# Graph layer in a two-batch pipeline: another order of the matrix units, with the side work moved to fit it

## The chip, the cores and the metric

One core of a Trainium2 chip. The metric is the device time of one execution of the program, in microseconds; the kernel before took 594.27 us (median of three runs, 592.4 to 595.8).

## What is computed

For each of B = 8 batches, with x of 2048 x 64 and a matrix W (adj) of 2048 x 2048, all float32:

```
Ws  = 0.5 * (W + W^T)
A   = sigmoid(U @ U.T)              # the same for all batches, U is 2048 x 16
K   = Ws * A
d   = rsqrt(max(K.sum(axis=-1), 1e-12))
y   = w_scale * (d_i * K_ij * d_j) @ x
out = layernorm(x + y, axis=-1)
```

## The kernel before, in words

**Units and chunks.** K is symmetric, so only S = (W + W^T) * A of the upper triangle is made. The 2048 rows are cut into four super blocks of 512; a unit (I, J) is the block of rows I and columns J, with I <= J: ten units (UNITS, L49), six off the diagonal and four on it. A unit has four chunks (k = 0 to 3) of 128 rows; a chunk is 512 columns wide, on the diagonal 512, 384, 256 and 128. Chunks are taken in pairs, 20 pairs a batch ("m0" to "m19"). S lies in s_store. The first DOUBLED units of the list have a place for each parity of the batch, the others one place.

**A batch takes three steps of the pipeline.** In step b, the engines build S of batch b, multiply S of batch p = b-1 with x, and normalise batch q = b-2. Steps 2 to 5 are a loop with two steps in its body (all_steps, L491); the others are unrolled.

**Building S.** SP loads W by 1 MB slots (a ring of four, W_SLOTS; an off-diagonal unit needs two loads, its mirror first, a diagonal unit one). TensorE turns the mirrored blocks into PSUM (turn_pair, L982; one of two double banks, "mirror"), VectorE adds the block of W to them (add_mirror, L660) and multiplies by A into s_store (times_a, L678). From there GpSimd adds the chunk to the column sums (colacc, L587 to L619; a chunk waits for the one before it) and ScalarE makes the row sums (sum_row, L850).

**Degrees.** At the end of a step TensorE adds up colacc over the partitions with a matrix of ones ("s0", sum_columns, L1011), ScalarE copies the result, TensorE turns it ("s1", L1031). VectorE adds the row sums, bounds and inverts (L681 to L697), ScalarE takes the root (L866), and VectorE scales x with half of it into x_scaled, even and odd super blocks apart (scale_x, L699). In the first step, the last three chunks don't go through GpSimd; TensorE adds them with the ones directly (PE_SUMS, L145 and L1023).

**Products.** y^T is summed in two PSUM banks. A unit (I, J) gives natural products (x of I with S, into J; L1077) and, off the diagonal and above it, back products (x of J with S turned, into I; L1085). For the latter TensorE turns blocks of S ("t0" to "t15", turn_group, L1054), ScalarE copies them to a ring of four slots (copy_back, L868), 30 tiles n a batch. Products stand in 16 groups of two halves ("g0" to "g31"), by STAGES (L58). Products into different halves of the partitions run side by side.

**Normalisation.** ScalarE copies y (L832), TensorE turns it ("y0", L1041), VectorE scales it into res (scale_y, L719). GpSimd adds x (residual, L562), VectorE takes the mean after pair MEAN_AT, GpSimd centres and squares (L570, L573), VectorE makes the variance after pair VARIANCE_AT (L729 to L735), ScalarE its root behind tile ROOT_AT (root_variance, L880), GpSimd multiplies (normalise, L577), ScalarE issues the store behind tile STORE_AT.

**What sets the order.** Each engine's queue is in program order. TensorE's is written out by hand, one string for each kind of step (ORDERS, L266; "a0" turns the next batch's pair 0). ScalarE walks through the same string: at each t it copies back that group's tiles and then makes the row sums of the pairs that are ready by then. GpSimd's side work stands ahead of the chunk after RESIDUAL_AT, CENTRE_AT and NORMALISE_AT (L592). VectorE goes pair by pair, with the side work at the pairs named in its step (L767). Before a unit's first product with A, VectorE waits until the S that it overwrites has been used (L668 to L676).

The lines that set the two waits which the text below comes back to:

```
if n == ROOT_AT and has(b, 2):          # ScalarE, behind the copy of tile n
    root_variance(q)
pool.wait_ge(s_ready, b * NC + c + 1)   # GpSimd, ahead of chunk c
pe.wait_ge(cols_added, cols_count(p, NCOL - len(direct)))   # TensorE, s0
```

Of the kernel before, what the change touches and what calls it, by code (L numbers as in the profile page):

```python
# [48 lines left out]
UNITS = [(0, 1), (2, 3), (0, 2), (1, 3), (0, 3), (0, 0), (2, 2), (1, 1), (3, 3), (1, 2)]  # L49
DOUBLED = 2  # L50
# [3 lines left out]
def both(*units):  # L54
# [3 lines left out]
STAGES = [both((0, 2)), both((1, 3)), both((0, 3)), both((0, 0), (2, 2)), both((1, 1), (3, 3)), both((1, 2)),  # L58
          [([(0, 1), (2, 3)], []), ([], [(0, 1), (2, 3)])]]
# [60 lines left out]
EARLY = 4  # L120
RING = [("pair", 0), ("pair", 1), ("y", 0)] + [("pair", m) for m in range(2, NP)]
# [8 lines left out]
def ring_before(what, n=0):  # L130
# [9 lines left out]
NCOL = sum(not (I == J and k == KB - 1) and not (k == 0 and FIRST_UNIT[J] == (I, J))  # L140
           for _, I, J, k, _, _ in CHUNKS) + sum(I == J for J, (I, _) in FIRST_UNIT.items())

PE_SUMS = [NC - 3, NC - 2, NC - 1]  # L145
assert all(CHUNKS[c][1] != CHUNKS[c][2] for c in PE_SUMS)
# [92 lines left out]
def first_odd(groups):  # L239
# [20 lines left out]
END_PAIR = 1  # L260
# [21 lines left out]
        t0 y0 t1 g0 g1 t2 g2 g3 t3 g4 g5 t4 g6 g7 t5 g8 g9 t6 g10 g11 t7 g12 g13 t8 g14 g15 g16 g17 t9 g18 g19
# [9 lines left out]
def propagate(nc, x, adj, U, w_scale, out):  # L292
    with ExitStack() as ctx:
# [27 lines left out]
        d_half = sbuf("d_half", [P, NT])  # L321
# [52 lines left out]
        s_ready = sem("s_ready")  # L374
        cols_added = sem("cols_added")
# [7 lines left out]
        d_halved = sem("d_halved")  # L383
# [6 lines left out]
        back_used = sem("back_used")  # L390
        y_copied = sem("y_copied")
# [160 lines left out]
        def _(pool):  # L552
# [26 lines left out]
            def step(b, parity):  # L579
# [9 lines left out]
                done = 0  # L589
                for c, (_, I, J, k, _, _) in enumerate(CHUNKS):  # L590
# [579 lines left out]
```

## Time and profile before

| | us |
|---|---|
| median of three runs | 594.27 |
| profiled execution, its own time | 592.3 |
| its span | 589.7 |
| TensorE busy | 499.8 (85%) |
| VectorE busy | 415.8 (71%) |
| ScalarE busy | 348.6 (59%) |
| GpSimd busy | 330.6 (56%) |
| mean granted clock of TensorE | 0.879 of full speed |

The span is the time from the first to the last instruction; the program's own time is 2.6 us longer. Busy time of TensorE counts matmuls, which run side by side and in a pipeline. In the rows, PE is TensorE, DVE VectorE, ACT ScalarE, POOL GpSimd; "L1077" is a line of the kernel before; a clock of 1.00 is 2.4 GHz, 0.50 is 1.2 GHz.

### The profile page before, as it was taken

The page shows a single profiled execution, that of the slowest core. Times are in us where ns is not written, and L with a number is a line of the kernel's source. Part 1 is how long each engine was busy: PE and PEld are TensorE (multiplying, and loading weights), DVE is VectorE, ACT ScalarE, POOL GpSimd, SP SyncE. Part 2 cuts the span into 40 slices and gives each one's busy share as a digit, 9 for nine tenths or more (in the row PEclk, how much of TensorE's full clock was granted, in tenths as well). Part 3 has the DMA queues.
Part 4 walks back from the last instruction along what each step waited for, and adds up shares of the span by engine and source line. Part 5 has one row for each costly group of instructions (what it writes and reads, how often), then busy time and mean ns, then how long its engine had stood idle before and what let it go on. Part 6 is the DMA issues. An engine that isn't in the chain of part 4 may idle for free.

```text
span 589.7 us, 16222 instructions
## 1 busy us (share of the span) xinstructions
PE 499.8 (85%) x5702; PEld 263.4 (45%) x5702; DVE 415.8 (71%) x776; ACT 348.6 (59%) x971; POOL 330.6 (56%) x296
## 2 busy tenths in 40 slices
PE   4999899958969695985969888797969896989983
PEld 4454445425435443543535444454535443534331
DVE  4788577778948796657867799497957797654023
ACT  4678646863557663672646743695647664684331
POOL 0575156564875579452795557663976569554100
PEclk9655799976979998995979979898979998899987
DMA  8799778985976989594795869788986989510101
GB/s 277 257 348 323 268 252 288 357 283 186 339 278 235 295 284 332 167 314 154 260 342 184 296 224 328 264 285 262 320 315 215 296 294 334 182 40 2 36 5 32
DMA packets 104993, 143.80 MB, mean 244 GB/s; under 512 B 39376, under 2 KB 39376, under 8 KB 104912
## 3 DMA queue, kind: packets, MB, share of 16 engines
q1 hardware_dynamic: 88208, 138.56, 69.6%
q10 hardware_dynamic: 16704, 4.20, 3.2%
q8 instruction: 47, 0.77, 0.5%
q14 instruction: 34, 0.28, 0.1%
HBM read 138.54 MB, written 4.19 MB: 242 GB/s over the span
## 4 chain that ended last, share of the span: by engine, by line
PE 65%; DVE 21%; issue 9%; ACT 3%; POOL 1%; DMA 1%; DVEq 0%; ACTq 0%; POOLq 0%
PE y L1077 26%; PE mirror L1007 12%; PE turned L1069 9%; PE y L1085 8%; DVE s_store L678 7%; DVE mirror L660 6%; DVE x_scaled L708 2%; PE turned L1021 2%; PE y L973 2%; PE turned L973 1%; PE y L975 1%; ACT back L875 1%; PE turned L975 1%; DVE squares L731 1%; DVE d_half L702 1%
## 5 line engine op out<-in xcount | busy, mean ns | idle before, releaser
L617 POOL TENSOR_TENSOR colacc<-colacc,s_store 128x512 f32<-128x512 f32 (+3 forms) x221 | 236.5, 1070 | 105.2 <-DVE s_store L678 88.9
L660 DVE TENSOR_TENSOR mirror<-mirror,w_ring 128x512 f32<-128x512 f32 (+1 forms) x320 | 180.7, 609 | 91.2 <-PE mirror L1007 85.8
L1077 PE MATMUL y<-s_store,x_scaled 128*64 128x512 f32 (+3 forms) x640 | 221.3, 586 | 3.6 <-DVE x_scaled L708 3.6
L875 ACT ACTIVATE back<-turned 128x512 f32<-128x512 f32 x240 | 131.5, 594 | 132.8 <-PE turned L1069 129.1
L1085 PE MATMUL y<-back,x_scaled 128*64 128x512 f32 (+3 forms) x576 | 197.7, 552 | 0.0
L678 DVE TENSOR_TENSOR s_store<-mirror,a_store 128x512 f32<-128x512 f32 (+1 forms) x320 | 178.2, 597 | 19.4 <-PE y L1085 19.2
L850 ACT ACTIVATE summed_row<-s_store 128x512 uint8<-128x512 f32 (+1 forms) x320 | 176.9, 561 | 1.3 <-DVE s_store L678 1.3
L1007 PEld LDWEIGHTS mirror<-ident,w_ring 64*128 64x128 f32 x2176 | 94.3, 154 | 81.2 <-issue 55.3
L1069 PE MATMUL turned<-ident,s_store 64*128 64x64 f32 x1920 | 90.8, 237 | 44.7 <-ACT back L875 36.8
L1007 PE MATMUL mirror<-ident,w_ring 64*128 64x64 f32 x2176 | 113.9, 246 | 13.0 <-DVE s_store L678 8.0
L1069 PEld LDWEIGHTS turned<-ident,s_store 64*128 64x128 f32 x1920 | 75.9, 148 | 91.0 <-issue 61.2
L608 POOL TENSOR_TENSOR colacc<-s_store 128x512 f32<-128x512 f32 (+1 forms) x32 | 36.4, 1139 | 98.7 <-DVE s_store L678 96.5
L1077 PEld LDWEIGHTS y<-s_store,x_scaled 128*64 128x64 f32 x640 | 54.0, 148 | 54.0 <-issue 43.1
L1085 PEld LDWEIGHTS y<-back,x_scaled 128*64 128x64 f32 x576 | 51.1, 143 | 29.6 <-issue 25.7
L850 ACT ACTIVATION_READ_ACCUMULATOR summed_row<-s_store 128x1 f32 x320 | 62.8, 196 | 0.0
L880 ACT ACTIVATE rstd<-var_inv 128x16 f32<-128x16 f32 x7 | 1.5, 215 | 46.9 <-DVE var_inv L735 46.9
L745 DVE TENSOR_TENSOR w_ring<-mirror,d_scale 128x512 f32<-128x512 f32 x2 | 1.4, 690 | 29.6 <-PE mirror L1050 29.6
L562 POOL TENSOR_TENSOR res<-res,x_in 128x1024 f32<-128x1024 f32 x7 | 16.6, 2374 | 6.3 <-DVE res L719 6.3
L708 DVE TENSOR_TENSOR x_scaled<-x_in,d_half 128x512 f32<-128x512 f32 x16 | 16.3, 1061 | 1.0 <-DVE d_half L702 0.9
L577 POOL TENSOR_TENSOR res<-res,rstd 128x1024 f32<-128x1024 f32 x7 | 13.3, 1902 | 5.7 <-ACT rstd L880 5.7
L1021 PE MATMUL turned<-colacc,ones 128*32 128x512 f32 x64 | 10.3, 717 | 5.2 <-POOL colacc L617 4.3
L857 ACT ACTIVATE a_store<-y 128x512 f32<-128x512 f32 (+1 forms) x20 | 11.4, 573 | 5.0 <-PE y L975 4.8
(71 smaller groups left out, 212.1 us busy)
## 6 DMA issues: line engine op xcount, KB each, us to landing
w_ring<-in_adj_dram SPq DMA_DIRECT2D x256, 512.0 KB, 6.4
x_in<-in_x_dram SPq DMA_DIRECT2D x8, 512.0 KB, 6.4
out_dram<-res ACTq DMA_DIRECT2D x7, 512.0 KB, 10.6
out_dram<-w_ring ACTq DMA_DIRECT2D x4, 128.0 KB, 2.1
res<-in_L_gnn_U_dram SPq DMA_DIRECT2D x1, 128.0 KB, 4.0
w_col<-in_L_gnn_w_scale_dram ACTq DMA_DIRECT2D x1, 0.5 KB, 3.4
```

What stands on the lines that cost most here:

```text
L608: pool.tensor_tensor(acc, chunk0[:, width0 - width:width0], chunk, ALU.add)\
L617: pool.tensor_tensor(acc, acc, chunk, ALU.add).then_inc(cols_added, 1)
L660: dve.tensor_tensor(chunk, chunk, row_halves(w_blocks(m, k, col0 // P, KB)), ALU.add).then_inc(summed, 1)
L678: dve.tensor_tensor(row_halves(s_store[:, at:at + width]), mirrored_chunk(parity, c), row_halves(a_store[:, a0:a0 + width]), ALU.mult).the ...
L708: dve.tensor_tensor(half_rows(x_scaled[:, :, :], odd), half_rows(x_in[parity][:, :, :], odd), half(d_half, odd).rearrange("p l (k o) -> p ...
L850: act.activation(summed_row[:, SB * (c % 2):SB * (c % 2) + width], s_store[:, at:at + width], ACT.Copy, accum_out=row_sums[:, KB * I + k, ...
L875: act.activation(row_halves(back[:, back_slot(parity, n), 0:width]), half_blocks(turned[:, :, at:at + width // 2]), ACT.Copy).then_inc(bac ...
L1007: last = pe.transpose(banks[:, h, at:at + H], w_ring[row_half(h), load % W_SLOTS, j, P * k:P * k + P], ident[row_half(h), row_half(h)])
L1021: last = pe.matmul(turned[32 * J:32 * J + 32, 0, :], ones[:, :], colacc[:, J * SB:J * SB + SB], start=True, stop=not any(CHUNKS[c][2] == J ...
L1069: last = pe.transpose(turned[:, h, to:to + H], s_store[row_half(h), at:at + P], ident[row_half(h), row_half(h)])
L1077: pe.matmul(y[lane(J), J % 2, P * block0:SB], x_scaled[:, KB * I + k, :], s_store[:, at:at + SB - P * block0], start=first[J] == ("natural ...
L1085: product = pe.matmul(y[lane(I), I % 2, 0:P * blocks], x_scaled[:, KB * J + k, :], back[:, back_slot(parity, n), into:into + P * blocks], ...
```

## The change

What it does, in the order of the diff:

- UNITS begins with the three diagonal units (2,2), (1,1), (3,3), which are those with two places (DOUBLED 2 to 3), then come the six wide ones, and (0,0) ends the batch. The stages of products end with the diagonal units; (1,2) moves ahead, and (0,1), (2,3) are in the middle, with four natural products a group and then none.
- y's place in the ring of mirror banks is behind pair 4, before it was behind pair 1. The order strings are new: a0 and a1 stand in the old step, "g31" stands between s0 and s1.
- PE_SUMS goes; GpSimd adds up all chunks, and clears the first 128 columns of three super blocks in each step.
- VectorE's wait before it overwrites S: it was for back products of the unit (or, for the first doubled one, all of the step); now it is for the unit's turns and its natural products, which signal now (naturals_used), of two steps back for doubled units.
- scale_x no longer makes d_half: x_scaled is made with d, and d_scale with half of w_scale. It stands behind the additions of pair 2; the row sums are added up after pair 0, the degrees after pair 1, y is scaled after pair 4. Its two halves wait for the products of their own half.
- MEAN_AT, VARIANCE_AT, RESIDUAL_AT, CENTRE_AT, NORMALISE_AT, ROOT_AT and STORE_AT move back.
- ScalarE copies the even bank of y as soon as its last unit is done, the odd one behind tile 1; it makes row sums one pair earlier.

```diff
-UNITS = [(0, 1), (2, 3), (0, 2), (1, 3), (0, 3), (0, 0), (2, 2), (1, 1), (3, 3), (1, 2)]
-DOUBLED = 2
+UNITS = [(2, 2), (1, 1), (3, 3), (0, 2), (1, 3), (0, 3), (1, 2), (0, 1), (2, 3), (0, 0)]
+DOUBLED = 3
-STAGES = [both((0, 2)), both((1, 3)), both((0, 3)), both((0, 0), (2, 2)), both((1, 1), (3, 3)), both((1, 2)),
-          [([(0, 1), (2, 3)], []), ([], [(0, 1), (2, 3)])]]
+STAGES = [both((0, 2)), both((1, 3)), both((0, 3)), both((1, 2)), [([(0, 1), (2, 3)], []), ([], [(0, 1), (2, 3)])],
+          both((0, 0), (2, 2)), both((1, 1), (3, 3))]
-EARLY = 4
-RING = [("pair", 0), ("pair", 1), ("y", 0)] + [("pair", m) for m in range(2, NP)]
+Y_AFTER = 4
+RING = [("pair", m) for m in range(Y_AFTER + 1)] + [("y", 0)] + [("pair", m) for m in range(Y_AFTER + 1, NP)]
-PE_SUMS = [NC - 3, NC - 2, NC - 1]
+    if len(stage) == 2:
+        units = stage[0][0]
+        assert stage == [(units, []), ([], units)]
+        return [([(I, J, i) for i in range(2 * k, 2 * k + 2) for I, J in units] if k < 2 else [],
+                 [[(I, J, k, KB)] for I, J in units]) for k in range(KB)]
+EVEN_DONE = UNIT_DONE[0, 0]
-MEAN_AT, VARIANCE_AT = 5, 9
-RESIDUAL_AT, CENTRE_AT, NORMALISE_AT = 5, 13, 21
-ROOT_AT, STORE_AT = 13, 26
+MEAN_AT, VARIANCE_AT = 8, 12
+RESIDUAL_AT, CENTRE_AT, NORMALISE_AT = 12, 19, 27
+ROOT_AT, STORE_AT = 18, 28
     "middle": """
-        m1 y0 t0 m2 t1 g0 g1 m3 t2 g2 g3 m4 t3 g4 m5 g5 t4 m6 g6 g7 t5 m7 g8 g9 t6 g10 m8 g11 t7 m9 g12 g13 t8
-        m10 g14 g15 m11 t9 g16 g17 t10 g18 m12 m13 g19 t11 g20 m14 g21 m15 t12 g22 m16 g23 m17 t13 g24 g25 m18
-        m19 t14 g26 g27 a0 t15 g28 g29 g30 g31 s0 s1""",
+        m2 m3 t0 g0 g1 t1 m4 g2 y0 t2 g3 m5 t3 m6 g4 m7 g5 t4 m8 g6 g7 m9 t5 g8 g9 m10 t6 g10 g11 t7 m11 g12 g13
+        m12 t8 g14 g15 m13 t9 g16 m14 g17 t10 g18 m15 g19 t11 g20 g21 m16 t12 g22 g23 t13 m17 g24 g25 m18 t14
+        g26 g27 m19 t15 g28 g29 a0 g30 s0 a1 g31 s1""",
+                fresh = colacc[:, SB:].rearrange("p (j n) -> p j n", n=SB)[:, :, 0:P]
+                pool.memset(fresh, 0.0).then_inc(cols_added, 1)
                 if k == 0:
-                    if u >= DOUBLED:
-                        if due(count := (b - 1) * NB + UNIT_DONE[I, J]):
-                            dve.wait_ge(back_used, count)
-                    elif u == 0:
-                        if due(count := (b - 1) * NB):
-                            dve.wait_ge(back_used, count)
+                    read = b - (1 if u >= DOUBLED else 2)
+                    if due(count := read * NB + UNIT_DONE[I, J]):
+                        dve.wait_ge(s_turned, count)
+                        dve.wait_ge(naturals_used, read * NC + NATURAL_DONE[I, J])
-                dve.tensor_scalar(d_half[:, :], d[:, :], 0.5, None, ALU.mult).then_inc(d_halved, 1)
-                dve.wait_ge(d_halved, p + 1)
...
+            def scale_d(p, parity):
+                dve.tensor_scalar(d_scale[parity][:, :], d[:, :], w_col[:, 0:1], 0.5, ALU.mult, ALU.mult).then_inc(d_scaled, 1)
                 for m in range(NP):
                     if has(b, 0):
                         add_mirror(b, parity, 2 * m)
                         add_mirror(b, parity, 2 * m + 1)
-                        if m == 1 and has(b, 2):
-                            sum_rows(p)
-                            degrees(p)
+                        if m == 2 and has(b, 2):
+                            scale_x(p, 1 - parity, 0)
+                            scale_x(p, 1 - parity, 1)
+                            scale_d(p, 1 - parity)
                         times_a(b, parity, 2 * m)
                         times_a(b, parity, 2 * m + 1)
+                        if m == 0 and has(b, 2):
+                            sum_rows(p)
                         if m == 1 and has(b, 2):
-                            scale_x(p, 1 - parity)
+                            degrees(p)
+                        if m == Y_AFTER and has(b, 2):
                             scale_y(q, parity)
-                direct = [] if has(p, 1) else PE_SUMS
...
-                pe.wait_ge(cols_added, cols_count(p, NCOL - len(direct)))
-                pe.wait_ge(s_ready, (p + 1) * NC - len(direct))
+                pe.wait_ge(cols_added, (p + 1) * NCOL)
+                pe.wait_ge(s_ready, (p + 1) * NC)
```

In the second step the string begins "t0 g0 m0 m1 t1 g1" and ends "m18 m19 a0 a1 s0 s1"; in the last one it begins "t0 y0 g0 g1 t1".

## Rows read from the trace of the kernel before

**Rows 1.** Windows of three steps: window and length, busy by engine (x instructions), clock, DMA.
```profile
64.08:128.99 64.91, 57.35 (x703) 28.70 (x703) 49.12 (x96) 43.20 (x125) 34.76 (x33) 0.95 0.84 288
...
262.31:334.30 71.99, 58.72 (x700) 32.13 (x698) 52.56 (x96) 40.16 (x117) 42.54 (x37) 0.83 0.76 251
...
463.82:528.23 64.41, 55.38 (x681) 29.03 (x681) 49.59 (x92) 40.11 (x117) 42.99 (x37) 0.92 0.70 231
```

**Rows 2.** Waits over the whole span: total us, times, longest.
```profile
ACT rstd L880 <- DVE var_inv L735: 46.9, 6, 8.2
...
DVE s_store L678 <- PE y L1085: 19.2, 10, 2.5
```

**Rows 3.** Timeline (start, us, what [idle before]), ScalarE and TensorE; one window.
```profile
497.20 0.22 ACT L880 ACTIVATE rstd<-var_inv 128x16 f32<-128x16 f32 x1 [7.93 <-DVE var_inv L735]
...
499.18 1.12 PE L1069 MATMUL turned<-ident,s_store 64*128 64x64 f32 x16 [5.60 <-ACT back L875]
...
500.00:505.00 5.00, 5.00 (x48) 2.94 (x46) 1.39 (x3) 2.64 (x8) 2.36 (x2) 0.54 0.88 313
```

**Rows 4.** Timeline at the boundary of 463.82, TensorE, GpSimd and VectorE.
```profile
463.82 1.07 PE L1021 MATMUL turned<-colacc,ones 128*32 128x512 f32 x8
...
468.33 0.71 PE L1069 MATMUL turned<-ident,s_store 64*128 64x64 f32 x16 [1.22 <-DVE deg L692]
...
469.40 3.15 POOL L617 TENSOR_TENSOR colacc<-colacc,s_store 128x512 f32<-128x512 f32 x2 [2.75 <-DVE s_store L678]
...
469.83 0.87 DVE L702 TENSOR_SCALAR d_half<-d 128x16 f32<-128x16 f32 x1
...
470.74 2.36 DVE L708 TENSOR_TENSOR x_scaled<-x_in,d_half 128x512 f32<-128x512 f32 x2
...
471.51 1.11 PE L1077 MATMUL y<-s_store,x_scaled 128*64 128x512 f32 x1
```

**Rows 5.** Timeline of VectorE in the same step.
```profile
480.28 1.27 DVE L678 TENSOR_TENSOR s_store<-mirror,a_store 128x512 f32<-128x512 f32 x2
...
505.84 0.62 DVE L660 TENSOR_TENSOR mirror<-mirror,w_ring 128x256 f32<-128x256 f32 x2
```

**Rows 6.** Timeline of GpSimd in the same step.
```profile
478.08 2.39 POOL L562 TENSOR_TENSOR res<-res,x_in 128x1024 f32<-128x1024 f32 x1
...
490.34 1.91 POOL L570 TENSOR_TENSOR res<-res,neg_mean 128x1024 f32<-128x1024 f32 x1
...
494.18 8.32 POOL L617 TENSOR_TENSOR colacc<-colacc,s_store 128x512 f32<-128x512 f32 x6
...
506.00 0.73 POOL L608 TENSOR_TENSOR colacc<-s_store 128x256 f32<-128x256 f32 x1 [3.50 <-DVE s_store L678]
```

**Rows 7.** Groups by line and form, TensorE's full-width products: busy, mean ns.
```profile
L1077 PE MATMUL y<-s_store,x_scaled 128*64 128x512 f32 x448 | 187.8, 631 | 3.6 <-DVE x_scaled L708 3.6
...
L1085 PE MATMUL y<-back,x_scaled 128*64 128x512 f32 x384 | 169.3, 625 | 0.0
```

**Rows 8.** Timeline after the first batch, TensorE and VectorE.
```profile
65.81 3.71 PE L1027 MATMUL turned<-s_store,ones 128*32 128x512 f32 x6
...
71.94 1.29 DVE L708 TENSOR_TENSOR x_scaled<-x_in,d_half 128x512 f32<-128x512 f32 x2
```

**Rows 9.** Timeline at the boundary of 128.99, GpSimd and TensorE.
```profile
123.38 5.51 POOL L617 TENSOR_TENSOR colacc<-colacc,s_store 128x512 f32<-128x512 f32 x4 [0.83 <-DVE s_store L678]
...
128.99 1.94 PE L1021 MATMUL turned<-colacc,ones 128*32 128x512 f32 x8 [4.32 <-POOL colacc L617]
...
132.18 1.06 PE L1007 MATMUL mirror<-ident,w_ring 64*128 64x64 f32 x16
...
139.42 1.11 PE L1077 MATMUL y<-s_store,x_scaled 128*64 128x512 f32 x1 [0.66 <-DVE x_scaled L708]
...
143.01 0.71 PE L1007 MATMUL mirror<-ident,w_ring 64*128 64x64 f32 x16
```

**Rows 10.** Timeline of TensorE where the loop turns back.
```profile
269.51 1.12 PE L1007 MATMUL mirror<-ident,w_ring 64*128 64x64 f32 x16 [4.86 <-issue]
```

More of the change, by code:

```diff
@@ L137 @@
 FIRST_UNIT = {J: next((I, K) for I, K in UNITS if K == J) for J in range(N // SB)}
-NCOL = sum(not (I == J and k == KB - 1) and not (k == 0 and FIRST_UNIT[J] == (I, J))
-           for _, I, J, k, _, _ in CHUNKS) + sum(I == J for J, (I, _) in FIRST_UNIT.items())
-PE_SUMS = [NC - 3, NC - 2, NC - 1]
-assert all(CHUNKS[c][1] != CHUNKS[c][2] for c in PE_SUMS)
+FRESH = [J for J, (I, _) in FIRST_UNIT.items() if I == J and J > 0]
+assert FRESH == [1, 2, 3]
+NCOL = 1 + sum(not (I == J and k == KB - 1) and not (k == 0 and FIRST_UNIT[J] == (I, J))
+               for _, I, J, k, _, _ in CHUNKS) + sum(I == J for J, (I, _) in FIRST_UNIT.items())
 def stage_groups(stage):
@@ L190 @@
 GROUPS, NB, UNIT_DONE, UNIT_GROUP = groups(STAGES)
+NATURALS = [chunk for natural, _ in GROUPS for chunk in natural]
+NATURAL_DONE = {unit: max(i for i, chunk in enumerate(NATURALS) if chunk[:2] == unit) + 1 for unit in UNITS}
+assert len(NATURALS) == NC
+EVEN_DONE = UNIT_DONE[0, 0]
+assert all(UNIT_DONE[unit] <= EVEN_DONE for unit in UNITS if unit not in ((1, 1), (3, 3)))
 END_GROUPS, end_count, _, _ = groups(END_STAGES)
@@ L390, in propagate @@
         back_used = sem("back_used")
+        naturals_used = sem("naturals_used")
         y_copied = sem("y_copied")
@@ L924, in step @@
                             copy_back(p, 1 - parity, n, placed, groups[item][1][-1][0])
-                            if n == ROOT_AT and has(b, 2):
+                            if n == 1 and has(b, 2):
+                                copy_y(q, 1, NB)
+                            if n == (ROOT_AT if has(b, 0) else END_STORE_AT - 1) and has(b, 2):
                                 root_variance(q)
@@ L939, in step @@
                     if has(b, 0) and has(b, 1) and (kind == "t" or (kind, item) == ("s", 0)):
-                        turned_pairs = [m for what, m in order[:i] if what == "m"]
-                        ready = max(turned_pairs[-1] - MIRROR_PAIRS, 0) if turned_pairs else 0
+                        multiplied = [ring_before("pair", m) for what, m in order[:i] if what == "m"]
+                        ready = max((n + 1 for what, n, earlier in multiplied if what == "pair" and not earlier), default=0)
                         for c in range(2 * rows, NC if kind == "s" else 2 * ready):
@@ L1078, in natural_product @@
                           s_store[:, at:at + SB - P * block0], start=first[J] == ("natural", I, J, k),
-                          stop=last[J] == ("natural", I, J, k))
+                          stop=last[J] == ("natural", I, J, k)).then_inc(naturals_used, 1)
             def back_product(p, parity, ends, n, piece, ends_tile):
```

68 lines of the change are left out of this document (29 added, 39 removed).

## The prediction, made before the changed kernel had run

> **What bounds the kernel now.** I read the times by step first, then the waits, then the timeline of one step and of two batch boundaries. A step here runs from the start of one batch's column sums ("s0", L1021) to the next; T is its start. [Rows 1] hold three of the steps. An ordinary middle step takes 64.4 us, of which TensorE is busy 55.4, VectorE 49.6, GpSimd 43.0. Nobody is full, so the step is a cycle of waits with TensorE nearest to the bound. The six steps from 128.99 to 528.23 take 399.2 us; the one in which the loop turns back is 72.0.
>
> The longest useful wait [rows 2] is ScalarE's for var_inv: 46.9 us over six steps. That isn't idle time of an unimportant engine: the root of the variance stands in ScalarE's queue behind tile n=13 (ROOT_AT), and the copy of tile 14, which t8 needs, is behind it. VectorE makes the variance only after pair 9. In the last middle step [rows 3] the root starts at 497.20 and TensorE, idle for 5.60 us, goes on at 499.18. It is once a step in the timeline. Then the granted clock is 0.54 over 500 to 505, against 1.00 before: t8 to g15, that I put at 3.5 us at full clock, last 6.0, so 2.5 more.
>
> The second loss is the boundary [rows 4]. s0 starts at 463.82, the first product of the next batch at 471.51, T+7.7. Between them TensorE does 5.0 us of work and waits 2.7; it then runs the first products at half clock, 1.4 lost. 64.4 - 5.6 - 2.5 - 2.7 - 1.4 = 52.2 us is TensorE's work in a step at full clock.
>
> **The change, part by part.**
>
> *Root of the variance to n=18, variance to pair 12.* VectorE takes 2.39 us for a full pair (two operations take 1.27, and the next two start 0.07 before their end) and 1.06 for a small diagonal pair (505.84) [rows 5]; a large one, by its 896 of 1024 columns, 2.14. With the boundary and the GpSimd run worked out below, the squares are there at T+18.6 + 8 x 1.40 + 2.35 + 3.84 = T+36.0 and var_inv 1.9 later, T+38.0 (pair 12 is through at T+35.3). TensorE's items up to t9 end near T+35.9, it wants tile 19's copy for g17 at T+38.3, and ScalarE gives it at T+38.8. So t8's wait goes and one of 0.5 us on g17 comes, inside TensorE's idle time before s0. The 5.6 + 2.5 us come off each middle step as far as TensorE is concerned.
>
> *The order of units.* The three diagonal units at the start carry 3 x 1280 columns where two full units and a half stood, so VectorE's side work (degrees, x_scaled, y) falls where its own work is light. The total of every engine is unchanged but for GpSimd: 24 full additions for 21 full ones, the first additions become 256 wide, three more copies, one memset: about 2 us more.
>
> *GpSimd is what is late next.* All 24 full chunks now lie in one run, from pair 6 to pair 17. Back to back they are 1.41 us apart (8.32 us for six: (8.32-1.28)/5; one alone is 1.28) [rows 6]. In the same run stand the residual (2.35), centre and square (490.34 to 494.18, 3.84), the normalisation (1.9, as its equal at 490.34), and behind it unit (0,0) with 1.5. That is 24 x 1.40 + 8.1 + 1.5 = 43.2 us from pair 6's first product to the last column addition, on which s0 waits. VectorE supplies these chunks in 34 us (12 pairs, mean and variance), so GpSimd ends 7 us behind it. Nothing before pair 6 can fill GpSimd, since those additions are small. Before, the diagonal units late in the step let it catch up.
>
> *The boundary.* While s0's result is copied, TensorE has a1 and g31 (0.3 and 0.65, by widths of 384 and of 128 and 256 columns) to do, and s1 starts at T+2.0 at full clock. m2, m3 and t0 (14, 6 and 16 turns; 16 take 0.71, and some 0.6 where they follow on [rows 4]) end at T+4.1. The degrees no longer wait for a pair added behind s1. d_half goes (0.87) and the wait on d is covered by pair 2's addition. x_scaled took 2.36 for both halves while GpSimd was adding [rows 4], and 1.29 where it was idle [rows 8]. In the new place GpSimd is idle. The chain from s1's end, T+2.5: degrees and inverse to 3.4, pair 2's addition to 4.5, x_scaled's even half to 5.1 and with it g0, both halves and d_scale to 6.0, pair 2's product 7.1, pair 3 8.1, pair 4 (m4 behind g0, g1, t1, at 8.2) 10.5, y 11.7, pair 5 12.8, m6 13.0, pair 6's first product T+14.8. By the Trainium skill (SBUF — State Buffer, "Who interferes with whom") a VectorE instruction with two SBUF inputs and a GpSimd one that reads SBUF exclude each other; the two rows of x_scaled agree. By this rule the additions of the long run are not slowed by L660 and L678, of whose inputs one lies in PSUM, as the run of six shows.
>
> At full clock a step would thus be 14.8 + 43.2 = 58.0 us. TensorE would need 52.2 + 1.2 (gap ahead of g0) + 0.6 (m16 on pair 14) = 54.0. It stands idle some 4 us before s0. Where that happens today, for 4.32 us before 128.99 [rows 9], the clock is at half from s0 on, the first product comes at T+10.4, and it is back at full at 143.01 (16 turns in 0.71), 3.6 us after the first product, though TensorE had turned tiles before, at half clock (132.18). So I take half clock up to the end of g1: s0 1.95, a1 0.45, g31 1.15, s1 0.7, m2 and m3 1.4, t0 0.9, s1 thus ending at T+4.3, pair 2's addition at 6.4, g0 at 7.1, g1's end at 10.6, m4 from 11.3 to 12.0, pair 4 to 14.2, y to 15.4, pair 5 to 16.6, pair 6's first product T+18.6. Step: 18.6 + 43.2 = 61.8 us. The Trainium skill (TensorE: Matmul & The Clock Gate, "PE-mode transpose") has it that transposes don't count as activity that brings the full clock; the row agrees, and by a clock that rose with any work the step would be 59.7.
>
> *Natural products signal (naturals_used), S freed when turned.* Back products signal today and take 0.625 us in the mean, natural ones that don't 0.631 [rows 7]; so 0 for 40 signals. From below nothing excludes a gain, but the rows leave no more than 0.006 each, 0.2 a step, either way; TensorE's idle time before s0 covers it. The earlier release removes VectorE's waits on L1085, 19.2 us in all [rows 2]; they were slack or were followed by waits on turns. A new wait: pair 14 waits for t11, some 2.9 us; behind it stand pairs 15 to 19. GpSimd is 5 us behind then, so nothing is starved.
>
> *First step.* Products of L1027 (65.81 to 69.52 [rows 8]) go; the last pair is small. s0 starts near 65.4 and lasts 1.95, so its result is 2.2 us earlier. x_scaled began at 71.94 and its first half took 0.65; less 2.2 and d_half's 0.2, products start at 70.2 for 72.6, as g0 now stands ahead of m0 and m1. From 72.6 the old step had 52.1 us to the end of TensorE's work at 124.7 (128.99 less 4.32); m0, m1 and a1 add 1.2, pair 19 and GpSimd's last addition 0.5. T1 = 124.0, where it was 129.0 behind GpSimd's run of four [rows 9].
>
> *Loads.* The queue on SP has the same 16 loads a batch; x's load moves behind to the last slot and stands ahead of that load, 12 us before it is wanted. The four slots are full when the six wide units begin. VectorE takes a wide unit in 4.8 us plus side work, GpSimd's pace makes it 6 or more on average: 0 here, at most 1 us a step.
>
> *Loop end.* TensorE idles 4.86 us there [rows 10]; kept.
>
> *Last step.* 589.7 - 528.2 = 61.5 us; half clock at its start costs 0.6 to the first product and 1.1 on the products after: 63.2.
>
> **Sum** against the profiled execution: 124.0 + 58.0 (T1's boundary comes after little idle time) + 5 x 61.8 + 4.9 + 63.2 = 559.1 us of span. That execution took 592.3 for a span of 589.7, so 561.7; the median of the runs is 594.3, 2.0 above it: **563.7 us**. Its own range is 553 to 574 (the clock, SP and signal bounds).
>
> **Rivals.**
> (A) GpSimd isn't the bound, its additions overlap as one alone (1.28 and less) and its side work slips in: TensorE's 54.0 holds. 124 + 6 x 54.0 + 4.9 + 61.5 + 4.6 = 519. Against it: every back-to-back run in [rows 6, 9] is at 1.40. Chance 0.07.
> (B) The clock stays high over the boundary, as at 463.82, where s0 took 1.07 us: steps of 58.0, 124 + 6 x 58.0 + 4.9 + 61.5 + 4.6 = 543. For it: the idle time before s0 is shorter, 4 us, than any that I saw followed by a half clock (4.32). Chance 0.24.
> (C) The root is late again at n=18, by several us and not by 0.5, and TensorE goes to half clock behind it. The six steps keep their 399.2 less 1.0 each at the boundary: 124 + 393.2 + 61.5 + 4.6 = 583. Against it: a late root here costs only its lateness, and GpSimd's lag covers it. Chance 0.11.
> (D) Slower. GpSimd's run is slowed by VectorE: at 469.40 two additions next to x_scaled took 3.15, 1.87 apart [rows 4]. If the wide run went so, 24 x 0.46 = 11 us a step more, 72.8: 630. It decides from a spacing of 1.60 on, where a step passes the 66.5 of today. Against it: the run of six. Chance 0.05.
> (E) The parts cancel, within 0.5% of 594.3. Chance 0.04, with 0.01 of it slower.
>
> **Chances.** Forecast 0.49, B 0.24, C 0.11, A 0.07, D 0.05, E 0.04. A measurement of this kernel can tell about 0.5% from no change. Faster: 0.91, same 0.03, slower 0.06. The range 534 to 584 takes in the forecast, B and C and leaves out A, D and E, 0.16, and little of the others.
>
> **What would show it.** Right: GpSimd without a gap from pair 6 to the last addition, 42 to 44 us; column sums waiting for colacc L617 3 to 5 us in each middle step; no wait over 1 us of t8 on ScalarE; steps of 60 to 63 us; x_scaled at 0.65 each; half clock from s0 to g1. Wrong: GpSimd idle inside the wide run, or TensorE waiting for back copies behind the root of the variance, or a step under 57.

## The result, and the profile after

The changed kernel takes 554.95 us (median of four runs, 552.9 to 556.2) where the kernel before, on the same chip, takes 593.34 (591.8 to 595.8): a ratio of 0.937, 95% interval 0.933 to 0.941. The forecast was 563.7 us with a range of 534 to 584. Measured again with the last experiments, the unaltered kernel gave 0.938 (0.935 to 0.941).

The steps of the changed kernel, from one start of the column sums to the next, in its profiled execution of 551.4 us of span. Columns as in [rows 1]:

```profile
0.00:68.36 68.36, 56.84 (x400) 31.83 (x401) 48.16 (x92) 45.83 (x120) 37.44 (x44) 0.61 0.85 280
68.36:130.67 62.31, 56.68 (x700) 29.63 (x701) 45.47 (x89) 41.69 (x121) 36.71 (x37) 0.93 0.85 291
130.67:190.46 59.79, 54.76 (x683) 29.30 (x683) 51.70 (x97) 39.47 (x116) 44.44 (x41) 0.94 0.92 319
190.46:247.90 57.44, 53.17 (x697) 28.38 (x697) 48.23 (x90) 38.52 (x110) 44.45 (x41) 1.00 0.89 304
247.90:311.20 63.30, 55.93 (x696) 29.65 (x696) 52.51 (x97) 40.48 (x121) 44.50 (x41) 0.95 0.87 291
311.20:368.76 57.56, 53.21 (x697) 28.48 (x697) 49.41 (x94) 39.45 (x115) 44.51 (x41) 1.00 0.91 307
368.76:426.80 58.04, 52.45 (x697) 27.71 (x698) 50.69 (x95) 39.70 (x117) 44.47 (x41) 1.00 0.95 323
426.80:484.82 58.02, 52.31 (x691) 27.81 (x692) 46.99 (x89) 39.57 (x115) 44.45 (x41) 0.99 0.74 242
484.82:551.40 66.58, 50.93 (x440) 22.67 (x440) 15.67 (x30) 20.83 (x41) 8.04 (x4) 0.86 0.07 17
```

The last middle step went from 64.4 to 58.0 us, and the granted clock in it from 0.92 to 0.99. The step in which the loop turns back went from 72.0 to 63.3. All six steps between the second and the last together went from 399.2 to 354.2 us. TensorE's busy time in them fell from 339.8 to 321.8 us for nearly the same instructions, so some 18 of these 45 us are the same work in less time, which goes with the higher clock, and the rest is less waiting. Part of the gain is given back at the ends: the first step takes 68.4 us for 64.1 (66.0 when measured again), and the last one 66.6 for 61.5, at a lower clock (0.86 for 0.92).

The waits over the whole span that answer to [rows 2]:

```profile
DVE s_store L682 <- PE turned L1073: 14.7, 6, 2.9
...
ACT rstd L890 <- DVE var_inv L739: 9.4, 6, 2.0
...
PE turned L1073 <- ACT back L885: 7.5, 17, 1.7
...
PE turned L1031 <- POOL colacc L623: 5.5, 4, 2.6
```

The wait at the root fell from 46.9 us to 9.4, none over 2.0, and TensorE's waits for copied tiles are 7.5 us in 17 places, none over 1.7, where one of 5.4 to 6.0 stood in each middle step [rows 3]. VectorE's new wait on turns is 14.7 us in six steps, up to 2.9.

GpSimd's timeline in the last middle step, from pair 6 on:

```profile
441.81 1.28 POOL L623 TENSOR_TENSOR colacc<-colacc,s_store 128x512 f32<-128x512 f32 x1 [1.54 <-DVE s_store L682]
443.04 2.38 POOL L567 TENSOR_TENSOR res<-res,x_in 128x1024 f32<-128x1024 f32 x1
445.37 9.83 POOL L623 TENSOR_TENSOR colacc<-colacc,s_store 128x512 f32<-128x512 f32 x7
455.16 1.90 POOL L575 TENSOR_TENSOR res<-res,neg_mean 128x1024 f32<-128x1024 f32 x1
457.14 1.90 POOL L578 TENSOR_TENSOR y_t<-res 128x1024 f32<-128x1024 f32 x1
458.99 11.20 POOL L623 TENSOR_TENSOR colacc<-colacc,s_store 128x512 f32<-128x512 f32 x8
470.15 1.90 POOL L582 TENSOR_TENSOR res<-res,rstd 128x1024 f32<-128x1024 f32 x1
472.02 11.19 POOL L623 TENSOR_TENSOR colacc<-colacc,s_store 128x512 f32<-128x512 f32 x8
...
484.26 0.45 POOL L623 TENSOR_TENSOR colacc<-colacc,s_store 128x128 f32<-128x128 f32 x1
```

No row behind the first shows idle time: one run of 42.9 us from 441.81 to 484.71, and the sums start at 484.82. In the step of 190.46 the same run goes from 206.14 to 247.77, 41.6 us.

TensorE at three boundaries, of which that of 426.80 answers to [rows 4]:

```profile
128.98 0.65 PE L1018 MATMUL mirror<-ident,w_ring 64*128 64x64 f32 x14 [2.12 <-DVE s_store L682]
...
426.80 1.06 PE L1031 MATMUL turned<-colacc,ones 128*32 128x512 f32 x8 [3.25 <-issue]
...
431.90 0.64 PE L1081 MATMUL y<-s_store,x_scaled 128*64 128x512 f32 x1 [1.38 <-DVE x_scaled L710]
...
484.82 1.94 PE L1031 MATMUL turned<-colacc,ones 128*32 128x512 f32 x8 [3.73 <-issue]
...
491.34 0.69 PE L1054 MATMUL mirror<-ident,y_t 64*128 64x64 f32 x8 [1.25 <-ACT y_t L842]
```

The granted clock (the third number from the end) over the stretches that follow three of the sums:

```profile
130.67:133.67 3.00, 2.23 (x36) 1.25 (x37) 2.97 (x10) 1.09 (x3) 1.68 (x4) 1.00 1.06 390
133.67:136.67 3.00, 1.50 (x24) 1.15 (x21) 2.97 (x8) 2.36 (x7) 0.12 (x1) 0.72 1.05 384
136.67:140.67 4.00, 4.00 (x24) 1.82 (x22) 1.96 (x6) 1.23 (x7) 1.41 (x3) 0.50 0.98 349
...
426.80:436.80 10.00, 8.62 (x128) 4.80 (x129) 8.12 (x22) 5.76 (x16) 3.22 (x7) 1.00 0.74 230
...
484.82:496.00 11.18, 8.83 (x64) 3.76 (x66) 3.52 (x8) 2.88 (x6) 2.34 (x1) 0.50 0.01 1
```

At 426.80 the sums take 1.06 us: full clock, though TensorE had been idle for 3.25 us, and it stays full for the next 10 us. There the first product comes at T+5.1, pair 6 at T+15.0. At 130.67 the sums are at full clock too, but it falls to half some 4 us later. At 484.82, after 3.73 us, they take 1.94: half clock. At 426.80 and 484.82 the idle time counted as "issue" ends with GpSimd's last addition.

### The profile page after: what moved, and what is told of

The parts are those of the page before. It is cut to its first block, busy times and chain, and to the rows that moved or that the text cites. A ratio compares the mean times of both kernels' runs of the same rounds, so it can differ in the third digit from the quotient of the medians.

```text
span 551.4 us, 16288 instructions
## 1 busy us (share of the span) xinstructions
PE 486.3 (88%) x5696; PEld 255.5 (46%) x5696; DVE 408.8 (74%) x768; ACT 345.5 (63%) x971; POOL 349.0 (63%) x331
## 4 chain that ended last, share of the span: by engine, by line
PE 59%; DVE 16%; issue 13%; DMA 4%; ACT 3%; POOL 2%; SPq 1%; DVEq 1%; POOLq 0%; ACTq 0%
PE y L1081 23%; PE mirror L1018 11%; PE turned L1073 9%; PE y L1089 6%; DVE s_store L682 6%; DVE mirror L666 5%; DMA w_ring<-in_adj_dram 4%; PE y L984 2%; ACT back L885 2%; PE turned L1031 1%; PE y L986 1%; PE turned L984 1%; PE turned L986 1%; POOL colacc L623 1%; PE mirror L1054 1%
## 5 line engine op out<-in xcount | busy, mean ns | idle before, releaser
L623 POOL TENSOR_TENSOR colacc<-colacc,s_store 128x512 f32<-128x512 f32 (+1 forms) x224 | 259.4, 1158 | 54.9 <-DVE s_store L682 36.0
L1081 PE MATMUL y<-s_store,x_scaled 128*64 128x512 f32 (+3 forms) x640 | 206.7, 553 | 8.4 <-DVE x_scaled L710 8.4
L682 DVE TENSOR_TENSOR s_store<-mirror,a_store 128x512 f32<-128x512 f32 (+1 forms) x320 | 178.8, 599 | 20.4 <-PE turned L1073 14.7
L1089 PE MATMUL y<-back,x_scaled 128*64 128x512 f32 (+3 forms) x576 | 193.8, 545 | 0.0
L1018 PEld LDWEIGHTS mirror<-ident,w_ring 64*128 64x128 f32 x2176 | 92.5, 148 | 83.0 <-issue 62.5
L1018 PE MATMUL mirror<-ident,w_ring 64*128 64x64 f32 x2176 | 113.0, 241 | 12.5 <-DVE s_store L682 10.8
L1073 PEld LDWEIGHTS turned<-ident,s_store 64*128 64x128 f32 x1920 | 73.5, 143 | 58.7 <-issue 40.3
L1073 PE MATMUL turned<-ident,s_store 64*128 64x64 f32 x1920 | 88.0, 231 | 10.5 <-ACT back L885 7.5
L1081 PEld LDWEIGHTS y<-s_store,x_scaled 128*64 128x64 f32 x640 | 52.8, 138 | 61.4 <-issue 47.7
L615 POOL TENSOR_TENSOR colacc<-s_store 128x256 f32<-128x256 f32 x32 | 23.3, 729 | 77.0 <-DVE s_store L682 77.0
L1089 PEld LDWEIGHTS y<-back,x_scaled 128*64 128x64 f32 x576 | 48.1, 138 | 18.6 <-issue 10.9
L575 POOL TENSOR_TENSOR res<-res,neg_mean 128x1024 f32<-128x1024 f32 x7 | 13.3, 1904 | 1.5 <-DVE neg_mean L731 1.5
L578 POOL TENSOR_TENSOR y_t<-res 128x1024 f32<-128x1024 f32 x7 | 13.3, 1895 | 0.9 <-POOL res L575 0.7
## 6 DMA issues: line engine op xcount, KB each, us to landing
out_dram<-res ACTq DMA_DIRECT2D x7, 512.0 KB, 11.9
```

The source lines that it names most:

```text
L615: pool.tensor_tensor(acc, chunk0[:, width0 - width:width0], chunk, ALU.add)\
L623: pool.tensor_tensor(acc, acc, chunk, ALU.add).then_inc(cols_added, 1)
L682: dve.tensor_tensor(row_halves(s_store[:, at:at + width]), mirrored_chunk(parity, c), row_halves(a_store[:, a0:a0 + width]), ALU.mult).the ...
L1018: last = pe.transpose(banks[:, h, at:at + H], w_ring[row_half(h), load % W_SLOTS, j, P * k:P * k + P], ident[row_half(h), row_half(h)])
L1073: last = pe.transpose(turned[:, h, to:to + H], s_store[row_half(h), at:at + P], ident[row_half(h), row_half(h)])
L1081: pe.matmul(y[lane(J), J % 2, P * block0:SB], x_scaled[:, KB * I + k, :], s_store[:, at:at + SB - P * block0], start=first[J] == ("natural ...
```

## The experiments

Ratios are to the kernel before on the same chip, each with its 95% interval. The theory: the gain is the wait at the root, and GpSimd's run now sets the step. The rivals: TensorE still sets it, or the clock or the earlier release carries part of the gain.

**1. The root alone, in the kernel before.** One constant is changed (the step without a further batch keeps the root behind tile 13).

```diff
-ROOT_AT, STORE_AT = 13, 26
+ROOT_AT, STORE_AT = 17, 26
```

> The kernel before with ROOT_AT 17 for 13 (in the last step the root stays behind tile 13), nothing else. Theory 1, the root of the variance held t8 and that is most of the gain: the 5.6 us wait and the 2.5 us of half clock behind it go in each of six steps; GpSimd is not late in this order, so a middle step is 56 to 58 us for 64.4 and the time about 548 to 556. Rival, the order of units is what gained and the late root only moves the wait to the next tile: under 10 us gained, 583 or more.

562.89 us, ratio 0.953 (0.948 to 0.959): 28 us, three quarters of the gain, and less than expected (a time of 548 to 556 us). ScalarE waits no more for var_inv in the six steps, and TensorE's waits for copied tiles fall from 36.8 us to 3.2. So 47 us of waiting gave back 28. Waits of this kernel that say where some of it went:

```profile
PE mirror L1007 <- DMA w_ring<-in_adj_dram: 11.4, 8, 3.9
...
DVE s_store L678 <- PE y L1085: 10.4, 7, 2.1
```

The loads of W, never late before, are late eight times once the steps are shorter.

**2. and 3. GpSimd's run shorter and longer by one addition.** In the changed kernel x is added by VectorE ahead of the mean, or it is added twice by GpSimd.

```diff
             def mean(q, parity):
+                dve.wait_ge(y_scaled, q + 1)
+                dve.tensor_tensor(res[:, :, :], res[:, :, :], x_in[parity][:, :, :], ALU.add).then_inc(x_added, 1)
```

> The kernel after, with x added by VectorE ahead of the mean instead of by GpSimd. Theory, GpSimd's run is the bound of a middle step: 2.35 us less of it, so each of the six steps is 2.3 shorter (57.5 to 55.2 inside the loop), until TensorE's own 54 holds; time 555 less 12 to 14, about 541 to 543. Rival, TensorE or VectorE bounds the step: VectorE's 1.2 to 2 us more make it 0 to 2 us a step slower, 555 to 567.

554.46 us, ratio 0.939 (0.935 to 0.943): nothing gained by 2.4 us less work a step, where 12 to 14 us were expected. Timelines of VectorE and GpSimd, in a step in the loop and (last row) in the last middle step:

```profile
210.14 1.29 DVE L722 TENSOR_TENSOR res<-res,x_in 128x1024 f32<-128x1024 f32 x1
...
205.00 8.93 POOL L616 TENSOR_TENSOR colacc<-colacc,s_store 128x512 f32<-128x512 f32 x6 [1.82 <-DVE s_store L675]
...
210.43 2.15 POOL L616 TENSOR_TENSOR colacc<-colacc,s_store 128x512 f32<-128x512 f32 x1
...
215.91 2.63 POOL L616 TENSOR_TENSOR colacc<-colacc,s_store 128x512 f32<-128x512 f32 x2 [1.98 <-DVE s_store L675]
...
222.41 10.74 POOL L616 TENSOR_TENSOR colacc<-colacc,s_store 128x512 f32<-128x512 f32 x8
...
451.28 2.71 POOL L616 TENSOR_TENSOR colacc<-colacc,s_store 128x512 f32<-128x512 f32 x2 [0.73 <-DVE s_store L675]
```

Now GpSimd runs dry inside its run, for 1.98 and 0.73 us: VectorE, which has the addition, is late with its chunks. Beside that, one GpSimd addition, which starts 0.29 us behind VectorE's, takes 2.15 us where the others take 1.28. This row holds the whole 0.9 us by which the group of six is longer than at the 1.35 us spacing of (10.74 - 1.28)/7 elsewhere in the same step. The Trainium skill (SBUF — State Buffer, "Who interferes with whom") has VectorE and GpSimd share one pair of ports as an exclusive lock, which a VectorE instruction with two SBUF inputs takes part in. The rows agree, since the addition of x reads both operands from SBUF.

> The kernel after, with x added twice by GpSimd (the output holds x twice in all batches but the last): 2.35 us more in GpSimd's run. Theory: each step is 2.4 longer at least. TensorE then is idle some 5.5 us before s0, and if idle time of over 3.7 us brings half clock, as before 484.82 and not before 426.80, the boundary costs up to 3.8 more: six steps of 60.3 to 64.1, time 569 to 592. Rival, GpSimd has slack: 555 to 558.

569.83 us, ratio 0.966 (0.960 to 0.972): some 16 us lost. (The output of this kernel holds x twice in all batches but the last.) In the profiled execution the six steps between the second and the last are 3.3, 3.8, 2.0, 2.3, 2.4 and 4.5 us longer, and the last is 0.8 shorter. The added work is 2.4 us in each. Where a step lost clearly more, half clock came with it: at 130.51, 193.56 and 440.39 the sums took 1.94 us. So more work on GpSimd costs in full, and less, at this place, saves nothing.

**4. g31 ahead of the sums**, which takes 0.65 us of TensorE's work out of the boundary and puts it where the engine waits for GpSimd.

```diff
-        g26 g27 m19 t15 g28 g29 a0 g30 s0 a1 g31 s1""",
+        g26 g27 m19 t15 g28 g29 a0 g30 g31 s0 a1 s1""",
```

> The kernel after, with g31 ahead of s0 in the three loop orders of the middle steps (steps 2 to 6): s1 then waits for the copied sums. Theory: TensorE is idle before s0, so g31 costs nothing there, and behind s0 there is a1 (0.3 us) against a copy of 0.7: s1 starts at the same T+1.85 or a little before T+2.1 of now, and the time stays within 1 us, 554 to 556. Rival, the products behind s0 are what shortens the boundary: 0.7 us a step more, 559.

555.70 us, 0.940 (0.936 to 0.944): no difference that can be measured. The interval is 2 us to either side, so some tenths of a microsecond a step could not be seen.

**5. VectorE normalises.** GpSimd's multiplication by rstd (1.90 us, late in the run) goes to VectorE, between the addition and the product of pair 14. The first two lines are GpSimd's, the others VectorE's.

```diff
-                        if c == NORMALISE_AT + 1:
-                            normalise(q)
...
+                        if m == 14 and has(b, 2):
+                            normalise(q)
```

> The kernel after, with the multiplication by rstd on VectorE, between the addition and the product of pair 14, where VectorE waits 2.7 us for t11. The run with the residual on VectorE showed why it gained nothing: VectorE's 1.29 and its mean came right behind one another, pair 9 was late, and GpSimd idled 0.7 to 2.0 us inside its run. Here GpSimd is behind by five chunks. Theory, GpSimd's run is the bound: 1.87 us less a step, less up to 1.2 where the two exclude each other, so 0.7 to 1.9 a step, 4 to 11 us: 544 to 551. Rival, the bound has become TensorE together with VectorE: 553 to 557.

548.07 us, 0.930 (0.926 to 0.934): 4 to 5 us less than the changed kernel, within what the theory had expected (544 to 551). But 1.9 us less in each of six steps would be 11, and the traces of experiments 11 and 12 show little of the gain in those steps. Two things differ from experiment 2: the work is taken late from the run, where chunks wait for GpSimd, and it is put where VectorE waits for t11. No run separates them.

**6. The second step's string** as in the middle steps, with its m18 and m19 spread out and g30, g31 around the sums.

```diff
-        t15 m16 g28 g29 m17 g30 g31 m18 m19 a0 a1 s0 s1""",
...
+        t14 g26 g27 m19 t15 g28 g29 a0 g30 s0 a1 g31 s1""",
```

> The kernel after, with the middle steps' spacing of the turns in the second step too, and g30, s0, a1, g31, s1 at its end in place of g30 g31 m18 m19 a0 a1 s0 s1. In the kernel after TensorE waits 2.12 + 0.41 + 0.23 us in the last 3.8 us of that step for VectorE's products of pairs 16 to 19, with nothing to do between. Theory: these waits go and g31 fills the copy: 62.3 us become 58 to 60, 2.5 to 4 us, time 551 to 553. Rival, the loads pace that step: 0 to 1 us, 554 to 555.

549.93 us, 0.934 (0.930 to 0.938), 2 us better, at the edge of what can be told. Its second step is 60.9 us for 62.3 (58 to 60 were expected) and the third 57.6 for 59.8. For the second step the row at 128.98 above, where TensorE waits 2.12 us for the mirror bank, is the place. In the third the difference goes with the clock: 1.00 over the whole step here, against 0.94, with half clock from some 4 us behind the sums of 130.67.

**7. y0 behind g0 and g1 in the step without a further batch.**

```diff
-        t0 y0 g0 g1 t1 g2 g3 t2 t3 g4 g5 t4 g6 g7 t5 g8 g9 t6 g10 g11 t7 g12 g13 t8 g14 g15 g16 g17 t9 g18 g19
+        t0 g0 g1 y0 t1 g2 g3 t2 t3 g4 g5 t4 g6 g7 t5 g8 g9 t6 g10 g11 t7 g12 g13 t8 g14 g15 g16 g17 t9 g18 g19
```

> The kernel after, with y0 behind g1 in the last step: t0 g0 g1 y0 t1. Now the second half of y0 waits 1.25 us for y's odd bank, which ScalarE copies behind two tiles, and g0 comes at 491.96, 2 us after x_scaled. Theory: g0 starts 1.5 us earlier and the time is 1.5 us less, 553.5. Rival, half clock or the copies of t1 take it back: 0 to 0.5.

552.68 us, 0.938 (0.935 to 0.942): no measurable difference, although y0's second half had waited 1.25 us.

**8. S freed by the back products again,** as before the change; m16 has to stand behind g23 for it, so this run holds both edits.

```diff
-                        dve.wait_ge(s_turned, count)
-                        dve.wait_ge(naturals_used, read * NC + NATURAL_DONE[I, J])
+                        dve.wait_ge(back_used, count)
...
-        m12 t8 g14 g15 m13 t9 g16 m14 g17 t10 g18 m15 g19 t11 g20 g21 m16 t12 g22 g23 t13 m17 g24 g25 m18 t14
+        m12 t8 g14 g15 m13 t9 g16 m14 g17 t10 g18 m15 g19 t11 g20 g21 t12 g22 g23 m16 t13 m17 g24 g25 m18 t14
```

> The kernel after, with VectorE waiting for the back products of the unit (back_used) before it overwrites S, in place of the turns and the natural products; m16 has to stand behind g23 for it. Theory: the earlier release only shortens a wait of VectorE at pair 14 in whose time GpSimd has 5 us of work in hand; the release comes 1.5 us later, m16 to m19 are 1 to 2 us later, and GpSimd's last additions barely see it: 0 to 1 us a step, 555 to 561. Rival, the earlier release carries a part of the gain: 2 us or more a step, 567 or more.

561.98 us, 0.954 (0.950 to 0.957): 9 to 10 us slower than the changed kernel, a quarter of the whole gain. This lies between what the theory (up to 561) and its rival (from 567) had expected. In the profiled execution the loss is in three steps of the loop, 3.8, 2.0 and 3.5 us; the other three middle steps lose 0.3 to 0.4 each. Its waits:

```profile
DVE s_store L681 <- PE y L1088: 44.1, 15, 5.8
...
PE mirror L1017 <- DVE s_store L681: 25.0, 16, 3.5
```

VectorE waits 44.1 us for back products, and TensorE, in turn, 25.0 us for the mirror banks that VectorE holds meanwhile (10.8 in the changed kernel). The sums of the middle steps start without a wait for GpSimd: here TensorE is the later of the two.

**9. The changed kernel again.**

> The changed kernel once more, unaltered, so that the other three runs of this call have it on the same chip. Ratio 0.937 (0.933 to 0.941) if the first measurement stands. Its steps should be 57.4 to 58.0 us between the column sums of the middle steps. A second question goes with it: whether TensorE stands at half clock behind the column sums at 68.4 and at 484.8 us again (there the sums took 1.94 us, elsewhere 1.06). If the clock goes by how long the engine had been idle, it does so at the same two places.

553.20 us, 0.938 (0.935 to 0.941). The half clock comes at the same two places, the first sums (66.02 here, and 1.94 us long) and the last (484.53, 3.92 us of idle time ahead, 1.94 long). The sums of 127.41 take 1.73 after an idle time of 0.31 us, where the first trace has 1.06.

**10. The root behind tile 15,** in the changed kernel.

```diff
-ROOT_AT, STORE_AT = 18, 28
+ROOT_AT, STORE_AT = 15, 28
```

> The root of the variance behind tile 15 again, and not behind tile 18, in the changed kernel. In its trace tiles 14 and 15 are copied by 338.4 us and the root's operand is there at 346.8, so ScalarE waits some 8.5 us in each of six steps (9.4 us in all now, then about 50). Tiles 16 and 17 come some 4.5 us later, up to 347.9; TensorE needs the first of them at 347.4 us. Theory (GpSimd's run sets the step, TensorE has slack): a stop of TensorE of 0.5 to 2 us that the wait for the last addition takes in; ratio 0.937 to 0.944. Rival (any stop of TensorE costs itself in full, as the waits at the root did in the kernel before): 8.5 us less what the ring of copies hides, 3 to 5 us a step, 18 to 30 us in all; ratio 0.967 to 0.988.

579.19 us, 0.982 (0.979 to 0.986): 26 us lost, as the rival had it. By step these are 6.0, 5.5, 4.8, 6.2, 2.7 and 1.4 us, and the granted clock in them is 0.86 to 0.97 where it was 0.94 to 1.00, so part of the loss is the clock behind the stop. In the loop TensorE has no slack. In the last two middle steps, where it had waited 3.25 and 3.73 us for GpSimd, that wait takes in a part. A stretch of one step of the loop, on ScalarE, TensorE, VectorE and GpSimd:

```profile
364.28 0.22 ACT L890 ACTIVATE rstd<-var_inv 128x16 f32<-128x16 f32 x1 [9.71 <-DVE var_inv L739]
...
365.67 1.12 PE L1073 MATMUL turned<-ident,s_store 64*128 64x64 f32 x16 [4.21 <-ACT back L885]
...
371.36 1.30 DVE L666 TENSOR_TENSOR mirror<-mirror,w_ring 128x512 f32<-128x512 f32 x2 [4.71 <-PE mirror L1018]
...
377.08 1.29 DVE L682 TENSOR_TENSOR s_store<-mirror,a_store 128x512 f32<-128x512 f32 x2 [4.42 <-PE turned L1073]
...
377.93 10.77 POOL L623 TENSOR_TENSOR colacc<-colacc,s_store 128x512 f32<-128x512 f32 x8 [5.39 <-DVE s_store L682]
```

This is how one wait travels: ScalarE waits 9.71 us, the ring of copies hides more than half, TensorE stops for 4.21, VectorE gets no turned block for 4.71 and then waits 4.42 for t11, and GpSimd, which was some 5 us behind, stands still for 5.39 in the middle of its run.

**11. and 12. What helped, together.** Experiments 5 and 6 in one kernel, and then 7 as well.

> VectorE normalises, and the second step has the new string, both together in the changed kernel. If the two gains lie in different steps and add up: 0.9301 and 0.934 against 0.937 give 0.927 (0.923 to 0.931). If TensorE has become the bound once GpSimd's run is 1.9 us shorter, and the second step's gain comes off the same idle time: no better than the better one alone, 0.930. Where GpSimd's run is the bound, s0 waits for it less than the 3.25 and 3.73 us seen before the last two sums.

546.55 us, **0.926 (0.923 to 0.930)**: 6 to 7 us faster than the changed kernel measured beside it, and the lowest time of this study, as the sum of the two gains had it. Its interval still touches that of experiment 5 alone.

> As both_changes, with y0 behind g0 and g1 in the step that has no further batch. Alone this made no difference that could be measured (0.9381). If it is worth what the last step showed, where y0's second half waited 1.25 us for ScalarE: 1 us less than both_changes, ratio 0.925. If it is worth nothing: the same as both_changes within 0.3 per cent.

547.11 us, 0.929 (0.925 to 0.933): the third edit adds nothing.

GpSimd's long run and TensorE's last two boundaries in the kernel with both:

```profile
421.76 1.94 PE L1032 MATMUL turned<-colacc,ones 128*32 128x512 f32 x8 [2.07 <-issue]
...
455.75 23.41 POOL L616 TENSOR_TENSOR colacc<-colacc,s_store 128x512 f32<-128x512 f32 x16
...
480.78 1.06 PE L1032 MATMUL turned<-colacc,ones 128*32 128x512 f32 x8 [2.69 <-issue]
```

The 16 additions are (23.41 - 1.28)/15 = 1.475 us apart, the two runs of eight in the changed kernel 1.416. So 15 x 0.06 = 0.9 of the 1.9 us saved are given back. Most of it is one addition, at 461.45, which takes 2.07 us beside VectorE's normalisation (461.03, 1.35 us).

Against experiment 6, which has the same string and leaves the multiplication on GpSimd, the six middle steps of experiment 11 are together only 1.2 us shorter (0.2 in experiment 12), and the last step is 1.5 us shorter (1.3). So a GpSimd run that is shorter by some 1 us a step bought almost nothing in the middle steps, as in experiment 2. The medians are further apart than these traces (4 to 5 us), and where the rest lies wasn't found.

## Why the prediction came out as it did

| | predicted | measured | again |
|---|---|---|---|
| start of the first sums | 65.4 | 68.4 | 66.0 |
| second step | 58.6 | 62.3 | 61.4 |
| third step | 58.0 | 59.8 | 60.2 |
| four ordinary middle steps | 61.8 each | 57.4, 57.5, 58.0, 58.0 | 59.0, 58.3, 58.1, 58.0 |
| step with the loop's end | 66.7 | 63.3 | 63.5 |
| last step | 63.2 | 66.6 | 66.6 |
| span | 559.1 | 551.4 | 551.1 |

**Root of the variance: held.** The wait fell away as said, and what came in its place is small. Experiments 1 and 10 show it from both sides: 28 us gained by moving it later in the old order, 26 lost by moving it three tiles back in the new one. No run tests the order of the units, or the boundary's new order, by itself.

**GpSimd's run as the next bound: held, with a limit.** 43.2 us were said, 41.6 to 42.9 measured; in the loop the additions are 1.35 us apart, in the unrolled steps 1.42, for the 1.40 of the sum. Experiment 3 shows that work added to it counts in full. But the prediction gave TensorE 54.0 us, 4 less than GpSimd. At 426.80 and 484.82 that fits: step less idle time is 54.8 and 54.3. In the loop the sums start 0 to 1.1 us after TensorE's own work, in steps of 57.4 and 57.5. The engines there are nearly tied, which experiments 2, 10 and 11 confirm. Of the 2 to 3 us of slack that the loop's steps lack against the last ones, 1.0 to 1.2 are one idle time inside each (1.23 us ahead of 221.03, 0.96 ahead of 341.57) for which the profile shows no wait, and 0.9 is more busy time (53.2 for 52.3).

**The boundary at full clock: held.** T+5.1 for the first product, as was said, T+15.0 for pair 6 (T+15.7 in the step of 190.46) where 14.8 was said.

**Half clock at the middle boundaries: failed.** This step of the forecast, "it stands idle some 4 us before s0", so half clock until g1's end, put 61.8 us on five steps. The idle time was shorter, 0 to 3.25 us, and at none of those five boundaries did the sums run at half clock (behind those of 247.90 half clock came 6 us later, after TensorE had been idle for 3.73 us at the turn of the loop, and the first products there took 1.06 to 1.11 us). That is 4.4 + 3.4 + 4.3 + 3.8 + 3.8 = 19.7 us of time that wasn't spent (in the loop's steps 1.2 of each, 24 x 0.05, are the closer additions). It is rival B, which had 0.24; its 543 us was too low because of the next point. At T1's boundary, for which the sum had full clock, the first products ran at half clock instead (130.67).

**First, second, third and last step: sized too low,** by 3.0, 3.7, 1.8 and 3.4 us. Of the first, 2.3 are absent from the second trace, where the clock over the stretch is 0.67 and not 0.61. The second step's 58.6 took its length from TensorE's old work and half a microsecond of tail; the tail held waits of 2.12, 0.41 and 0.23 us, and the new string of experiment 6 takes back 1.4 there. The third step's 1.8 us go with the half clock behind 130.67: in experiment 6, where it doesn't come, the step is 57.6. In the last step the granted clock is 0.50 from 484.82 to 496 us, and the first product comes at T+7.1, not T+5.8. In experiment 10 the clock stays at 1.00 for the first 20 us of this step, and it takes 64.4: so some 2.2 us are the clock's, of which 1.7 had been counted. The 2.9 us that remain over the old 61.5 arise in its first 13 us, and the sum had nothing for them. The products behind t3 start there at T+12.9 and in the kernel before at T+10.0. Ahead of them stand waits of 1.42 us for y and 1.18 for a copied tile, for one of 0.68; the order string of this step had changed.

**The earlier release of S: priced at 0, and it is worth up to 10 us.** "They were slack or were followed by waits on turns" was read off the old order, where these waits were 19.2 us. In the new order the same rule makes 44.1. The price of a part was taken in the company of the kernel before, not of the other parts. Experiment 8 moved m16 too, so how the 10 us divide between the release and the place that it allows m16 stays open.

That the sum came within 9 us was luck in part: a loss of 19.7 us that never came stood against 11.9 us of others that weren't seen.

## What to carry to other kernels

Where one engine's queue is written out by hand, look first for a cheap operation (here a root of 0.2 us) that waits in front of work for others: moving one constant gave three quarters of what the whole reordering gave. When engines are nearly tied, "the bound" isn't one engine: lengthening any of them costs, and shortening one by 1 to 2 us a step bought next to nothing in the steps themselves. Read the clock over the whole stretch behind a boundary, as one short instruction can still be at full clock while the next ones are not. Price each part in the new order, and test it by taking it out of the new kernel.

## What the runs showed of the hardware

The granted clock didn't follow from the idle time ahead of the sums alone. At the boundaries inside the pipeline the sums ran at half clock (1.93 or 1.94 us) behind idle times of 2.07, 2.23, 2.26, 2.37, 2.51, 4.17 and, before the change, 4.32 us. Behind 1.32, 1.88, 1.92 and 3.25 us they ran at full clock (1.06 or 1.07). At the end of the second step, with 0.22 to 0.24 us of idle time ahead, they ran at full clock in the first trace, where the clock fell some 4 us later, and took 1.93 or 1.94 us in experiments 3, 4, 7 and 10.

The length of the sums tells the clock only for that first microsecond. In experiment 6 the last sums take 1.07 us behind 3.85 us of idle time, and the clock is at half right behind them:

```profile
481.69:484.69 3.00, 1.89 (x18) 0.80 (x20) 0.33 (x2) 1.09 (x2) 0.00 (x0) 0.76 0.00 0
484.69:487.69 3.00, 1.75 (x30) 1.57 (x32) 1.71 (x5) 1.79 (x4) 0.00 (x0) 0.50 0.00 0
```

It is the same at the last boundary of experiments 2, 3, 7 and 11, where the sums take 1.06 us behind 2.40 to 2.91 us of idle time and the clock from T+3 to T+6 is 0.50. In experiments 8 and 10, whose last sums follow TensorE's work without a wait, it is 0.98 and 1.00 there. What decides between these cases wasn't found.

GpSimd's chained additions of 128x512 are 1.35 us apart in the steps of the loop and 1.42 in the unrolled ones, from the same lines; why was not tried. One of them next to a VectorE operation of 128x1024 with both inputs in SBUF took 2.15 us (experiment 2) or 2.07 us (experiment 11) instead of 1.28.
